# Order of semaphore waits in a four-layer diffusion transformer kernel on 8 cores

### What is the reference?

```python
def layer(x, ...):                       # the pattern of all seven stages
    h = _ln(x) * (1 + scale) + shift     # "ln", "lnx", "hT"
    q, k, v = h @ w_q + b_q, ...         # "q", "k", "v"
    scores = q @ k / sqrt(8)             # "tk": scores and their maximum
    attn = softmax(scores)               # "ex": turned probabilities
    o = (attn @ v) @ w_o + b_o           # "pv", "save", "oT", "onT", "proj"
    x = x + gate * o
    h = _ln(x) * (1 + scale2) + shift2
    x = x + gate2 * (act(h @ w_1 + b_1) @ w_2 + b_2)   # "ha", "hb", "down"
```

### What was edited?

Where a piece waits for several semaphores, the order of the waits is turned so that the one that is met last in time is named last, right ahead of the work. ScalarE's "tk" piece no longer waits for `filled`, which the wait for `max_found` implies, since VectorE waits for `filled` before it finds the maximum. Nothing else of the program changes.

```diff
@@ -914,8 +914,8 @@
                     b = u[1]
+                    pool.wait_ge(emptied_by_scalar.sem, emptied_by_scalar[("tk", u, n)])
                     pool.wait_ge(taken_out.sem, taken_out[u, n, 3])
-                    pool.wait_ge(emptied_by_scalar.sem, emptied_by_scalar[("tk", u, n)])
                     exps = unturned(b, n)[:, 0:4 * LC]
@@ -1011,10 +1011,10 @@
                     (s, b), n = x[1:]
+                    if s and n == 0:
+                        act.wait_ge(filled.sem, filled[("oT", (s - 1, b), TQ[s - 1] - 1)])
                     act.wait_ge(summed.sem, summed[("pv", x[1], n * HB[s] + HB[s] - 1, T - 1 if s == SELF0 else 0)])
-                    if s and n == 0:
-                        act.wait_ge(filled.sem, filled[("oT", (s - 1, b), TQ[s - 1] - 1)])
                     act.copy(OG[:, b, n * S:(n + 1) * S], output(x[1])[:, :]).then_inc(saved.sem, 1)
@@ -1024,8 +1024,19 @@
                 empty = emptied_by_scalar.sem
-                act.wait_ge(filled.sem, filled[x])
                 src = bank(x)
+                if x == ("hT", BOTH, 0):
+                    act.wait_ge(emptied_by_vector.sem, emptied_by_vector[("mod", 0)])
+                elif x[0] == "hT" and MOD_OF.get((x[1][0], x[2])) is not None:
+                    act.wait_ge(emptied_by_vector.sem, emptied_by_vector[mod_piece(MOD_OF[x[1][0], x[2]])])
+                if x[0] == "tk":
+                    (s, b), n = x[1:]
+                    slots = PQ_SLOTS[b]
+                    if n >= slots:
+                        act.wait_ge(scored.sem, scored[("ex", x[1]) + item_range(s)[n - slots]])
+                    act.wait_ge(max_found.sem, max_found[x])
+                else:
+                    act.wait_ge(filled.sem, filled[x])
                 if x[0] == "kstack" and x[1] == BOTH:
@@ -1047,7 +1058,6 @@
                 if x == ("hT", BOTH, 0):
-                    act.wait_ge(emptied_by_vector.sem, emptied_by_vector[("mod", 0)])
                     act.activation(hT[:, :, :].rearrange("p b q -> p (b q)"), src[:, :], ACT.Identity,
@@ -1057,7 +1067,6 @@
                     else:
-                        act.wait_ge(emptied_by_vector.sem, emptied_by_vector[mod_piece(mod)])
                         ins = act.activation(hT[:, b, 0:n], src[:, 0:n], ACT.Identity,
@@ -1093,12 +1102,6 @@
                 if x[0] == "tk":
-                    (s, b), n = x[1:]
-                    act.wait_ge(max_found.sem, max_found[x])
-                    slots = PQ_SLOTS[b]
-                    if n >= slots:
-                        act.wait_ge(scored.sem, scored[("ex", x[1]) + item_range(s)[n - slots]])
                     for i in range(CB[s]):
@@ -1263,6 +1266,8 @@
                     return
+                if name in ("proj", "down") and bias_row(x[1], int(name == "down")) is not None:
+                    dve.wait_ge(biased.sem, biased[(x[1], int(name == "down"))])
                 dve.wait_ge(filled.sem, filled[x])
@@ -1397,9 +1402,7 @@
                 if name in ("proj", "down"):
-                    (s, b), which = x[1], int(name == "down")
-                    if bias_row(x[1], which) is not None:
-                        dve.wait_ge(biased.sem, biased[(x[1], which)])
+                    s, b = x[1]
                     xs = X[:, b * TH:b * TH + TQ[s], :].rearrange("p t c -> p (t c)")
@@ -1584,13 +1587,15 @@
                         if n == 0:
-                            pe.wait_ge(emptied_by_scalar.sem, emptied_by_scalar[("q", x[1])])
                             pe.wait_ge(s_blocks, c + 1)
...
                             pe.wait_ge(s_const, 1)
+                        if n == 0:
+                            pe.wait_ge(emptied_by_scalar.sem, emptied_by_scalar[("q", x[1])])
+                        if masked:
                             one = slice(n * GROUP_ROWS, n * GROUP_ROWS + 1)
@@ -1618,13 +1623,13 @@
                     s, b = x[1]
-                    pe.wait_ge(emptied_by_scalar.sem, emptied_by_scalar[("onT", x[1])])
                     i = GATE_OF.get((s, 0))
...
                         matrix = Wg[:, RAW_AT[i][0]:RAW_AT[i][0] + C]
+                    pe.wait_ge(emptied_by_scalar.sem, emptied_by_scalar[("onT", x[1])])
                     for t in range(TQ[s]):
@@ -1638,13 +1643,13 @@
                     last = NI // HB[s] - 1
+                    i = GATE_OF[(s, 1)]
+                    at = RAW_AT[i][0]
+                    pe.wait_ge(weighted.sem, weighted[i])
                     if LAYER[s] == 1:
...
                         pe.wait_ge(emptied_by_scalar.sem, emptied_by_scalar[("ha", x[1], last)])
-                    i = GATE_OF[(s, 1)]
-                    at = RAW_AT[i][0]
-                    pe.wait_ge(weighted.sem, weighted[i])
                     for t in range(TQ[s]):
```

More of the change, by code:

```diff
@@ L1013, in do @@
                     (s, b), n = x[1:]
-                    act.wait_ge(summed.sem, summed[("pv", x[1], n * HB[s] + HB[s] - 1, T - 1 if s == SELF0 else 0)])
                     if s and n == 0:
                         act.wait_ge(filled.sem, filled[("oT", (s - 1, b), TQ[s - 1] - 1)])
+                    act.wait_ge(summed.sem, summed[("pv", x[1], n * HB[s] + HB[s] - 1, T - 1 if s == SELF0 else 0)])
                     act.copy(OG[:, b, n * S:(n + 1) * S], output(x[1])[:, :]).then_inc(saved.sem, 1)
```

### What did one profiled run look like?

The page is one execution under the profiler, slowest core; times in us unless marked ns, Lnnn a source line. Parts: engine busy times, 40 slices in busy tenths (PEclk is TensorE's granted clock), DMA queues, the critical chain, the costliest instruction groups (busy, mean ns, idle before and its releaser), DMA issues.

```text
span 317.3 us, 8312 instructions; the slowest of 8 cores (313.4 to 317.3 us)
## 1 busy us (share of the span) xinstructions
PE 286.1 (90%) x3034; PEld 188.7 (59%) x3034; DVE 214.0 (67%) x862; ACT 201.0 (63%) x554; POOL 89.2 (28%) x140
## 2 busy tenths in 40 slices
PE   8599989999999979999999999598889999878776
PEld 3258546555666657777666766265569767534432
DVE  5846989589870246456789895979969979433231
ACT  5370575868689867977958964367735266526353
POOL 5000046520230054007274461666641100000110
PEclk9976899999999999999999999879999999999999
DMA  6799000000000000000000000000000000000000
GB/s 154 247 311 342 10 2 3 3 3 2 1 5 4 2 0 2 3 2 2 3 2 2 4 0 3 0 3 1 2 0 3 2 0 2 4 0 0 2 1 8
DMA packets 3032, 9.05 MB, mean 29 GB/s; under 512 B 739, under 2 KB 1968, under 8 KB 2608
## 3 DMA queue, kind: packets, MB, share of 16 engines
q1 hardware_dynamic: 2760, 8.48, 8.7%
q10 hardware_dynamic: 232, 0.05, 0.1%
HBM read 8.41 MB, written 0.07 MB: 27 GB/s over the span
## 4 chain that ended last, share of the span: by engine, by line
PE 51%; DVE 25%; ACT 11%; POOL 6%; issue 5%; DMA 1%; DVEq 0%; ACTq 0%; POOLq 0%
PE bank L1444 12%; DVE mmax L1359 4%; PE outputs L1741 4%; PE bank L1688 3%; PE bank L1557 3%; PE bank L1496 3%; PE bank L1597 3%; PE bank L1636 3%; PE bank L1460 3%; ACT PQ_others L1104 2%; DVE left L1384 2%; ACT L989 2%; POOL xhat L910 2%; POOL rstd L905 2%; PE bank L1582 2%
## 5 line engine op out<-in xcount | busy, mean ns | idle before, releaser
L1460 PE MATMUL bank<-spread_out 128*128 128x512 bf16 (+11 forms) x214 | 53.6, 328 | 3.9 <-ACT PQ_others L1104 1.4
L905 POOL TENSOR_TENSOR rstd<-veps,half_neg 128x1 f32<-128x1 f32 x27 | 15.1, 560 | 137.1 <-DVE veps L1172 137.0
L1359 DVE TENSOR_REDUCE mmax<-bank 128x1 f32<-128x512 f32 x64 | 40.9, 682 | 10.8 <-PE bank L1557 10.6
L1005 ACT ACTIVATE PT<-bank 128x512 f32<-128x512 f32 x64 | 34.8, 601 | 8.8 <-PE bank L1688 8.6
L1104 ACT ACTIVATE PQ_others<-bank,shift 128x77 f32<-128x77 f32 (+1 forms) x144 | 33.4, 335 | 8.1 <-DVE shift L1387 5.5
L1104 ACT ACTIVATE PQ<-bank,shift 128x77 f32<-128x77 f32 (+2 forms) x96 | 29.4, 407 | 10.6 <-DVE shift L1366 9.3
L1366 DVE TENSOR_REDUCE shift<-bank 128x4 f32<-128x308 f32 (+2 forms) x56 | 27.1, 515 | 10.7 <-PE bank L1597 8.5
L1460 PEld LDWEIGHTS bank<-spread_out 128*128 128x128 bf16 x214 | 20.5, 103 | 21.6 <-issue 3.2
L1262 DVE COPY PT<-bank 77x512 f32<-77x512 f32 (+2 forms) x32 | 21.7, 681 | 12.6 <-PE bank L1444 11.9
L1007 ACT ACTIVATE PT<-bank 77x512 f32<-77x512 f32 (+2 forms) x40 | 23.2, 596 | 5.3 <-PE bank L1444 4.8
L1444 PE MATMUL bank<-ident,PQ_others 128*77 128x128 f32 (+1 forms) x144 | 22.0, 279 | 3.0 <-POOL PQ_others L922 2.4
(11 more groups left out here) (163 smaller groups left out, 598.7 us busy)
## 6 DMA issues: line engine op xcount, KB each, us to landing
W<-in_w SPq DMA_DIRECT2D x1, 1920.0 KB, 26.2
ada_then_heads<-in_ada SPq DMA_DIRECT2D x1, 1664.0 KB, 10.3
Wg<-in_raw SPq DMA_DIRECT2D x1, 1088.0 KB, 19.0
rows<-in_row SPq DMA_DIRECT2D x1, 896.0 KB, 16.5
context_then_hidden<-in_wc SPq DMA_DIRECT2D x1, 512.0 KB, 13.4
rope<-in_rope SPq DMA_DIRECT2D x1, 512.0 KB, 20.2
vrows<-in_vrow SPq DMA_DIRECT2D x1, 448.0 KB, 12.1
W<-in_w SPq DMA_DIRECT2D x1, 384.0 KB, 19.8
```

The source lines that it names most:

```text
L905: pool.tensor_tensor(rstd[:, b, 0:n], veps[:, b, 0:n], half_neg[:, 0:n], ALU.pow)\
L1005: act.activation(to, frm, ACT.Exp, scale=SCALE).then_inc(ready_by_scalar.sem, 1)
L1359: dve.tensor_reduce(mmax[:, b, t, h:h + 1], src[:, :], AX, ALU.max).then_inc(empty, 1)
L1460: pe.matmul(to[:, 0:n], operands[:, 0:P], operands[:, 0:n], start=True, stop=True)
```

### How long did it take before?

| what | value |
|---|---|
| time, median of three | 318.7 us |
| span of the profiled execution, slowest core (7) | 317.3 us |
| spans of the 8 cores | 313.4 to 317.3 us |
| mean granted TensorE clock, per core | 0.972 to 0.983 |
| TensorE busy | 286.1 us (90%) |
| VectorE busy | 214.0 us (67%) |
| ScalarE busy | 201.0 us (63%) |
| GpSimd busy | 89.2 us (28%) |

### What did the forecast say?

Gains were bounded by the chain's issue time, some 16 us of 317.3; 30 handoffs x 0.03 us is 0.9 us, partly swallowed by TensorE's other work, so 0.7 us off gave 318.0 us, range 315.6 to 319.4.

### Faster or slower?

Run time stayed within half a per cent, up by 0.47%.

The kernel after takes 320.11 us, the median of 20 runs (318.94 to 321.83), beside 318.67 us for the kernel before in 20 runs (317.65 to 319.83). The ratio is 1.0047, with a 95% interval of 1.003 to 1.0063: slower by about 1.5 us, where 318.0 us and no loss were forecast.

The account below looks back on a forecast made before the run.

Parts of the forecast that it names:

- 30 handoffs won at 0.03 us each: Handoffs between engines on the chain that ended last: 0.9 us in sum, of which 0.7 us was taken off the time.
- the handling of waits: Whole kernel: no arithmetic goes, so only waits on the last-ending chain count; its issue time is 5%, some 16 us.
- A spared or turned wait: Read from tail gaps before the exponential and hT: each worth about 0.02 to 0.04 us, at hT and proj perhaps nothing.
- The rows that the prediction read: Tail chain pieces: issue 0.02, ScalarE's queue 0.02, issue 0.05 us before the exponential; 0.03 us from TensorE to hT.
- The count of handoffs, 25 to 35: Handoffs estimated on the chain out of about 130 touched, among them 15 ScalarE waits for a maximum and 8 VectorE waits.
- The strongest way to end slower: Four-unit interleaved stretch: earlier exponentials or projections shift bank order, a fixed-order queue waits elsewhere, 320.5 us; slower had chance 0.07.

### Why was the prediction wrong?

The prediction was 318.0 us in a range of 315.6 to 319.4, from a sum of 30 handoffs won at 0.03 us each. Measured were 320.11 us beside 318.67, 0.47% slower (0.3 to 0.63%).

The main cause is that a late wait that is named last is not the wait that the instruction carries. The instruction carries the one named first; the others stand ahead of it in a queue instruction, so that work whose late wait is named last starts a queue step later. With one needless, long-met wait added at 397 places of ScalarE and VectorE the kernel took 323.22 us when it was named ahead of the late wait and 319.35 us when behind it, with the same instructions. The change is called to put the late wait last, and does; for this way of building the program it should have been first. The kernel before already had it first at nearly all places that were turned (one pair of GpSimd, near 215 us of every core, is the exception that the chains show). With the turned pairs alone the tail, the last 41 us, grew by 0.76 us and the 212 us ahead of it by 1.18; with the spared wait alone they shrank by 0.26 and 0.35. The sums, 0.50 and 0.83 us, are what the whole change lost, 0.50 and 0.81.

Point by point:

- That the handling of waits is all that is at stake, and only on the chain, was right. The tail's loss of 0.50 us in 41 adds up to 0.55 from single gaps. Where a pair of waits was turned the other way at 119 copies and exponentials into PT, one gap fell by 0.07 us and the time did not move (ratio 1.0005, 0.9985 to 1.0025), since the next piece then waited for TensorE's scores, which came almost as late.
- The step that failed is "A spared or turned wait is thus worth about 0.02 to 0.04 us by my estimate, and at hT and proj perhaps nothing". It priced two different things alike. The spared wait is worth a gain: with it alone the kernel took 317.23 us beside 318.65 (0.9967, 0.9949 to 0.9984), and each gap in the tail between the maximum and the exponential fell from 0.08 to 0.02 us, twice the step of 0.03 us that the sum took. A turned pair is a loss: with the turned pairs alone the kernel took 321.05 us beside 318.65 (1.0089, 1.0053 to 1.0124), 0.06 us more for each of hT, save and biased sum in the tail, 0.10 us more for TensorE's gap ahead of proj and down.
- The rows that the prediction read held the answer. The queue piece in the 0.09 us ahead of the exponential was the line of the wait named last there, the maximum, which was also the late one; had the last-named wait been carried, there could be no such piece. And hT, whose late wait was named first, had 0.03 us and no queue piece. The prediction took the first for the price of one wait more, and the second for a sign that the order did not matter; the two together said that the first place is the good one. Their difference, 0.06 us, was the size of the step, and not 0.02 to 0.04.
- The count of handoffs, 25 to 35, was about right: 12 turned ones and 4 spared ones on the 41 us of the tail, and ahead of it some 11 queue pieces and 3 gaps ahead of a projection a core. TensorE's turned waits alone cost 0.34 us in the tail of the cores with a steady clock, but only 0.1 us in the 212 us ahead of it, and 319.00 us in all beside 318.65 (1.0009, 0.9993 to 1.0025); the rest of the loss, in the tail and ahead of it, belongs to ScalarE, VectorE and GpSimd together, by difference.
- The strongest way to end slower was named as a shifted schedule among the four interleaved units, at 320.5 us. The time was close to it by luck, for the reason was another: the tail, with one unit in flight, holds 0.50 us of the loss, and of the 0.8 us ahead of it some 0.6 are nine more queue steps on the chains of each core, as that from VectorE to GpSimd in the top-16 stage, 0.08 us before and 0.15 after. Whether the last 0.2 us are such a shift stays open.

### What carries over to other kernels?

Where an instruction needs several semaphores, look in the chain of waits for a queue piece between the late producer and the work: its line is a wait that the instruction does not carry. Here the late wait had to be named first, and dropping a wait that another implies paid by itself; the two halves of one tidy-up had opposite signs, and should be timed apart. Such a step is worth 0.06 to 0.1 us, and only where the handoff ends the chain: in a tail with one unit in flight nearly all do, under other work few. The turned pairs alone cost 0.76 us in the 41 us of the tail and 1.2 us in the 212 us ahead of it.

### What did the runs show of the hardware that was not expected?

- The step behind a late wait that is not carried differs by engine: 0.06 to 0.07 us on ScalarE and VectorE (gaps of 0.02 to 0.03 grow to 0.09), 0.10 us on TensorE ahead of proj and down (0.04 to 0.14), 0.07 us on GpSimd (0.08 to 0.15).
- A needless wait that is met in time costs little: 397 of them, named behind the late one, made 319.35 us of 318.77 (1.0026, 1.0003 to 1.0048).
- A third wait needs no queue instruction of its own: the 72 exponentials had one each, with two waits or with three, and when one wait was spared the 51 with two lost theirs and the 21 with three kept it.
- In single profiles the first 65 us vary by about 1 us with the same instructions (the first single-tile rstd at 64.8 or 65.9 us in the median of the cores), more than half of what this change does.
